# A transformer tower: the attention output projection in three passes of split values and weights, and other places for a few buffers

## The diff under test

The output projection takes its two operands split into an f32r part and the rest, in three matmuls for each one of before. ScalarE copies the attention output out of PSUM as `OTh`, VectorE writes the rest `OTl`. Once per layer ScalarE copies the weight to `Woh` and GpSimd subtracts it, in the place of the loaded weight, to `Wol`. To make room, the third block of P, its transposed copy and `qz`, which only global steps use, get tensors of their own that lie in the place of `W1h`; `bias` lies in the place of `xnh` and `xnl`; and some scratch tiles of the embedding and the final restore move from `OT` to `t2`.

```diff
-        Wo = sb("Wo", [P, PAIRS, DIM])
+        Woh = sb("Woh", [P, PAIRS, DIM], f32r)
+        with ExitStack() as raw_weights:
+            Wo = raw_weights.enter_context(nc.sbuf_tensor("Wo", [P, PAIRS, DIM], f32))
+        Wol = sb("Wol", [P, PAIRS, DIM], f32r)
...
+        with ExitStack() as global_only:
+            PrX = global_only.enter_context(nc.sbuf_tensor("PrX", [P, 2, 2, 2, P], f32))
+            PTX = global_only.enter_context(nc.sbuf_tensor("PTX", [P, 2, 2, P], f32))
+            qz = global_only.enter_context(nc.sbuf_tensor("qz", [P, 2, 2, P], f32))
         W1h = sb("W1h", [P, KD, 2 * HID], f32r)
...
-        OT = sb("OT", [P, PAIRS, SEQ])
+        OTh = sb("OTh", [P, PAIRS, SEQ], f32r)
+        OTl = sb("OTl", [P, PAIRS, SEQ], f32r)
...
 # TensorE, out_project
-                    pe.wait_ge(w_o, 16 * (layer + 1))
+                    pe.wait_ge(g_wol, 2 * (layer + 1))
...
                     for m in range(KD):
-                        last = mm(ps[:, m * SEQ:(m + 1) * SEQ], Wo[:, a, m * P:(m + 1) * P], OT[:, a, :],
-                                  start=(a == 0 and m == 0), stop=(a == PAIRS - 1), skip_group_check=True)
+                        to, cols = ps[:, m * SEQ:(m + 1) * SEQ], slice(m * P, (m + 1) * P)
+                        mm(to, Woh[:, a, cols], OTh[:, a, :], start=(a == 0 and m == 0), stop=False,
+                           skip_group_check=True)
+                        mm(to, Woh[:, a, cols], OTl[:, a, :], start=False, stop=False, skip_group_check=True)
+                        last = mm(to, Wol[:, a, cols], OTh[:, a, :], start=False, stop=(a == PAIRS - 1),
+                                  skip_group_check=True)
...
 # ScalarE
+            def evac_o(b, u):
+
+                n = UNITS * b.n_a + u
+                act.wait_ge(pe_o, n + 1)
+                act.wait_ge(pe_wo, b.n_a)
+                f(OTh[:, 2 * u:2 * u + 2, :], O[:, :].rearrange("p (a q) -> p a q", a=2), ACT.Copy).then_inc(a_ot, 1)
+
+            def cut_wo(b):
+
+                layer = 0 if b.a.kind == "G" else b.a.layer + 1
+                act.wait_ge(w_o, 16 * (layer + 1))
+                for x in (slice(0, PAIRS // 2), slice(PAIRS // 2, PAIRS)):
+                    f(Woh[:, x, :], Wo[:, x, :], ACT.Copy).then_inc(a_woh, 1)
...
 # ScalarE, local_step
                 if b.a:
                     evac_q(b, 2)
+                    evac_o(b, 0)
+                    if isinstance(b.a.seq, int) and b.a.seq == 0:
+                        cut_wo(b)
...
                     evac_q(b, 3)
+                    evac_o(b, 1)
...
                     exps(b, 3)
+                    evac_o(b, 2)
...
                     evac_p(b, 3)
+                    evac_o(b, 3)
...
 # VectorE
             def evac_o(b, u):
                 n = UNITS * b.n_a + u
-                dve.wait_ge(pe_o, n + 1)
-                dve.wait_ge(pe_wo, b.n_a)
-                v.tensor_copy(OT[:, 2 * u:2 * u + 2, :], O[:, :].rearrange("p (a q) -> p a q", a=2)).then_inc(v_ot, 1)
+                dve.wait_ge(a_ot, n + 1)
+                v.tensor_tensor(OTl[:, 2 * u:2 * u + 2, :], O[:, :].rearrange("p (a q) -> p a q", a=2),
+                                OTh[:, 2 * u:2 * u + 2, :].bitcast(f32), ALU.subtract).then_inc(v_ot, 1)
...
 # VectorE, local_step
                 if b.a:
-                    evac_o(b, 0)
                     scale_p(b, 1)
                     evac_k(b, 2)
+                    evac_o(b, 0)
...
                     maxima(b, 2)
-                    evac_o(b, 1)
...
                     scale_p(b, 2)
                     evac_k(b, 3)
+                    evac_o(b, 1)
...
-                if b.a:
-                    evac_o(b, 2)
...
                     scale_p(b, 3)
+                    evac_o(b, 2)
...
 # GpSimd
+            def cut_wo(b):
+
+                layer = 0 if b.a.kind == "G" else b.a.layer + 1
+                for i, x in enumerate((slice(0, PAIRS // 2), slice(PAIRS // 2, PAIRS))):
+                    pool.wait_ge(a_woh, 2 * layer + i + 1)
+                    p.tensor_tensor(Wol[:, x, :], Wo[:, x, :], Woh[:, x, :].bitcast(f32), ALU.subtract).then_inc(g_wol, 1)
```

More of the change, by code:

```diff
@@ L143, in tower_kernel @@
         bO = sb("bO", [P, KD])
-        bias = sb("bias", [P, HALF], f32r)
         pick = sb("pick", [P, 6], f32r)
@@ L167, in tower_kernel @@
         kT = sb("kT", [P, 2, 2, SEQ])
-        qz = sb("qz", [P, 2, 2, P])
-        Pr = sb("Pr", [P, 2, 2, 2, 3, P])
+        Pr = sb("Pr", [P, 2, 2, 2, TT, P])
         nm = sb("nm", [P, 2, 8])
@@ L174, in tower_kernel @@
         rr = sb("rr", [P, 2, 8])
-        PT = sb("PT", [P, 2, 2, 3, P])
+        PT = sb("PT", [P, 2, 2, TT, P])
         Vm = sb("Vm", [P, INNER])
-        OT = sb("OT", [P, PAIRS, SEQ])
+        OTh = sb("OTh", [P, PAIRS, SEQ], f32r)
+        OTl = sb("OTl", [P, PAIRS, SEQ], f32r)
         xf = sb("xf", [P, KD, SEQ])
@@ L185, in tower_kernel @@
         bG = sb("bG", [P, MT])
+        with ExitStack() as global_only:
+            bias = global_only.enter_context(nc.sbuf_tensor("bias", [P, HALF], f32r))
         xnh = sb("xnh", [P, KD, SEQ], f32r)
@@ L191, in tower_kernel @@
         emb = [V[:, e, 0:TT * DIM].rearrange("p (t c) -> p t c", c=DIM) for e in range(2)]
-        cen = [xf, OT[:, 0:KD, :]]
+        cen = [xf, t2[:, 0, :].rearrange("p (k q) -> p k q", k=KD)]
         esum = sb("esum", [P, 2, TT])
@@ L202, in tower_kernel @@
         yb = [xf, V[:, 1, 0:KD * SEQ].rearrange("p (k q) -> p k q", k=KD)]
-        yo = [sqF, OT[:, 0:KD, :]]
+        yo = [sqF, t2[:, 1, :].rearrange("p (k q) -> p k q", k=KD)]
         S = ctx.enter_context(nc.psum_tensor("S", [P, 3, 512], f32))
@@ L223, in tower_kernel @@
         w_o, w_1, w_2, w_tab = sem("w_o"), sem("w_1"), sem("w_2"), sem("w_tab")
-        zeroed, tail_zeroed = sem("zeroed"), sem("tail_zeroed")
+        zeroed, tail_zeroed, qz_zeroed = sem("zeroed"), sem("tail_zeroed"), sem("qz_zeroed")
         pe_e, pe_n, pe_y = sem("pe_e"), sem("pe_n"), sem("pe_y")
@@ L233, in tower_kernel @@
         a_xs, a_warm = sem("a_xs"), sem("a_warm")
+        a_woh, a_ot = sem("a_woh"), sem("a_ot")
         a_wh, a_w1h = sem("a_wh"), sem("a_w1h")
@@ L245, in tower_kernel @@
         g_wl, g_w1l = sem("g_wl"), sem("g_w1l")
-        g_root, g_rn = sem("g_root"), sem("g_rn")
+        g_root, g_rn, g_wol = sem("g_root"), sem("g_rn"), sem("g_wol")
         g_add, g_rot = sem("g_add"), sem("g_rot")
@@ L540, in turn_p @@
                         at = (2 * e + x) * P
-                        of = Pr[:, u % 2, e, i, x, :] if i < 2 else Pr[:, u % 2, e, x, 2, :]
+                        of = Pr[:, u % 2, e, i, x, :] if i < 2 else PrX[:, u % 2, e, x, :]
                         last = nc.tensor.transpose(ps[:, at:at + P], of, idf[:, :])
@@ L563, in values @@
                         if b.a.kind == "G":
-                            mm(to[:, P:SEQ], V[:, 0, cols], p[:, 2, :], start=True, stop=False)
+                            mm(to[:, P:SEQ], V[:, 0, cols], PTX[:, a, e, :], start=True, stop=False)
                             last = mm(to[:, P:SEQ], V[:, 1, cols], p[:, 1, :], start=False, stop=True)
@@ L780, in _ @@
             pe.wait_ge(s_const, N_CONST)
-            pe.wait_ge(zeroed, 6)
+            pe.wait_ge(zeroed, 5)
             def turn_norm(s, e):
@@ L905, in exps @@
                             x = 8 + 2 * e + a
-                            last = f(Pr[:, u % 2, e, a, 2, :], S[:, 2, e * SEQ + a * P:e * SEQ + (a + 1) * P], ACT.Exp,
+                            last = f(PrX[:, u % 2, e, a, :], S[:, 2, e * SEQ + a * P:e * SEQ + (a + 1) * P], ACT.Exp,
                                      bias=nm[:, u % 2, i:i + 1], accum_out=rs[:, u % 2, x:x + 1])
@@ L914, in evac_p @@
                     act.wait_ge(pe_o, UNITS * b.n_a + u)
-                    to = PT[:, i, :, 0:2, :] if i < 2 else PT[:, :, :, 2, :].rearrange("p a e k -> p e a k")
+                    to = PT[:, i, :, :, :] if i < 2 else PTX[:, :, :, :].rearrange("p a e k -> p e a k")
                     f(to, T[i % 2][:, :].rearrange("p (e x k) -> p e x k", e=2, x=2), ACT.Copy).then_inc(a_pt, 1)
@@ L1081, in _ @@
             act.wait_ge(pe_n, SEQS)
+            act.wait_ge(qz_zeroed, 1)
             keep_norm(SEQS - 1)
@@ L1194, in scale_p @@
                 for a in range(2):
-                    x = Pr[:, u % 2, :, a, 0:2, :]
+                    x = Pr[:, u % 2, :, a, :, :]
                     v.tensor_tensor(x, x, r[:, :, a, :, None].to_broadcast((P, 2, TT, P)), ALU.mult).then_inc(v_p, 1)
                 if b.a.kind == "G":
-                    x = Pr[:, u % 2, :, :, 2, :]
+                    x = PrX[:, u % 2, :, :, :]
                     v.tensor_tensor(x, x, r[:, :, :, 1, None].to_broadcast((P, 2, 2, P)), ALU.mult).then_inc(v_p, 1)
@@ L1436, in _ @@
             dve.wait_ge(s_const, N_CONST)
-            dve.wait_ge(zeroed, 6)
+            dve.wait_ge(zeroed, 5)
             for row in (0, LOW):
@@ L1477, in _ @@
```

(6 more changed lines are left out.)

## The program it belongs to

```python
# DIM = 256, HEADS = 16, DIM_HEAD = 64, INNER = 1024, WINDOW = 64, DEPTH = 6
out = local_attention(q, k, v)                        # or the causal one, once
out = out.transpose(0, 2, 1, 3).reshape(b, n, INNER)
return out @ Wo                                       # [256, 1024] @ [1024, 256]
...
for i in range(DEPTH):
    x = attn_layer(shift_tokens(x), Wqkv[i], q_scale[i], k_scale[i], Wo[i]) + x
    x = ffn_layer(shift_tokens(x), ln_g[i], ln_b[i], W1[i], b1[i], W2[i], b2[i]) + x
```

## The kernel as it stood

| what | value |
|---|---|
| time, median of 3 runs | 3598.71 us (3593.77 to 3601.21) |
| the profiled execution: its time, its span | 3601.66 us, 3599.7 us |
| TensorE matmul busy (PE) | 3305.1 us, 92% |
| TensorE weight load busy (PEld, overlaps PE) | 2816.3 us, 78% |
| VectorE busy (DVE) | 2586.4 us, 72% |
| ScalarE busy (ACT) | 2180.3 us, 61% |
| GpSimd busy (POOL) | 1761.4 us, 49% |
| granted clock of TensorE, mean | 0.989 |
| chain that ended last, by engine | PE 54%, ACT 20%, DVE 13%, issue 11% |
| its largest line | the output projection, PE S L584, 10% |

### Its profile

One profiled execution on the slowest core, in us unless ns is written; L12 is line 12 of the kernel. 1 busy time (PEld: TensorE's weight loads), 2 busy tenths in 40 slices (PEclk: granted clock), 3 DMA queues, 4 the chain that ended last, 5 costly groups with the idle time before them and its releaser, 6 DMA issues.

```text
span 3599.7 us, 84161 instructions
## 1 busy us (share of the span) xinstructions
PE 3305.1 (92%) x28064; PEld 2816.3 (78%) x28064; DVE 2586.4 (72%) x7191; ACT 2180.3 (61%) x6607; POOL 1761.4 (49%) x1088
## 2 busy tenths in 40 slices
PE   3888888899999999999999999999999999999997
PEld 2666666688888888878888788888788887888886
DVE  6555455777777777777777877777777777777774
ACT  2555555665666665666666666656565656665653
POOL 6111113655555555565545555555564546655450
PEclk9999999999999999999999999999999999999999
DMA  4000001000010000001000100001000001000001
GB/s 108 4 4 3 6 15 31 31 2 0 0 40 13 25 1 0 18 24 36 1 0 0 41 29 9 0 0 30 23 25 1 0 0 40 29 9 0 0 0 48
DMA packets 45091, 58.36 MB, mean 16 GB/s; under 512 B 15632, under 2 KB 32012, under 8 KB 44696
## 3 DMA queue, kind: packets, MB, share of 16 engines
q1 hardware_dynamic: 43288, 50.78, 4.6%
q0 software_dynamic: 1536, 4.20, 0.4%
HBM read 50.77 MB, written 4.19 MB: 15 GB/s over the span
## 4 chain that ended last, share of the span: by engine, by line
PE 54%; ACT 20%; DVE 13%; issue 11%; ACTq 1%; DMA 0%; DVEq 0%; POOL 0%; POOLq 0%; SPq 0%
PE S L584 10%; PE A L459 6%; PE A L642 5%; PE A L461 5%; PE A L460 5%; ACT L921 3%; PE O L562 3%; DVE t L1218 3%; PE T L479 3%; ACT PT L916 3%; ACT Pr L899 3%; DVE qr L1214 2%; ACT Pr L902 2%; PE T L542 2%; PE S L630 2%
## 5 line engine op out<-in xcount | busy, mean ns | idle before, releaser
L1505 POOL TENSOR_TENSOR qr<-qr,t 128x512 f32<-128x512 f32 x448 | 593.8, 1326 | 1103.1 <-DVE t L1218 1103.1
L899 ACT ACTIVATE Pr<-Pr,nm 128x128 f32<-128x128 f32 x1536 | 594.6, 390 | 336.5 <-DVE nm L1172 336.5
L459 PE MATMUL A<-Wh,xsh 128*128 128x512 f32 x1344 | 579.4, 431 | 14.5 <-DVE xT L1305 12.8
L461 PE MATMUL A<-Wh,xsl 128*128 128x512 f32 x1344 | 533.6, 397 | 0.0
L460 PE MATMUL A<-Wl,xsh 128*128 128x512 f32 x1344 | 533.2, 397 | 0.0
L1514 POOL TENSOR_TENSOR rn<-ssq,minus_half 128x32 f32<-128x32 f32 x96 | 520.7, 5424 | 0.0
L1526 POOL TENSOR_TENSOR qr<-qr,rn 128x512 f32<-128x512 f32 x384 | 439.1, 1175 | 7.5
L584 PE MATMUL S<-OT,Wo 128*128 128x256 f32 x1792 | 415.3, 380 | 6.0 <-DVE G L1283 5.2
L916 ACT ACTIVATE PT<-T 128x512 f32<-128x512 f32 x480 | 261.7, 594 | 248.6 <-PE T L542 247.5
L1214 DVE TENSOR_TENSOR qr<-raw,tab 128x512 f32<-128x512 f32 x448 | 375.7, 839 | 13.1 <-ACT raw L845 12.6
L1196 DVE TENSOR_TENSOR Pr<-Pr,rr 128x512 f32<-128x512 f32 x448 | 373.9, 875 | 7.7
(11 more groups left out here) (147 smaller groups left out, 8019.6 us busy)
## 6 DMA issues: line engine op xcount, KB each, us to landing
Wraw<-in_l_wqkv SPq DMA_DIRECT2D x72, 256.0 KB, 2.9
W1raw<-in_l_w SPq DMA_DIRECT2D x6, 1364.0 KB, 5.8
Wo<-in_l_wo SPq DMA_DIRECT2D x6, 1024.0 KB, 5.6
W<-in_l_w SPq DMA_DIRECT2D x6, 640.0 KB
kept<-hT SPq DMA_DIRECT2D x8, 256.0 KB, 2.5
qr<-kept SPq DMA_DIRECT2D x1, 2048.0 KB, 7.8
tab<-in_tab_l SPq DMA_DIRECT2D x6, 256.0 KB, 3.2
Wraw<-in_wq SPq DMA_DIRECT2D x4, 256.0 KB, 5.9
```

Of the source, the lines that this page charges most:

```text
L459: mm(ps[:, :], xsh[:, k, toks], Wh[:, k, kind, cols], start=(k == 0 and b.q.kind == "L"), stop=False)
L461: last = mm(ps[:, :], xsl[:, k, toks], Wh[:, k, kind, cols], start=False, stop=(k == KD - 1))
L899: last = f(x, x, ACT.Exp, bias=nm[:, u % 2, i:i + 1], scale=-1.0, accum_out=rs[:, u % 2, i:i + 1])
L1505: p.tensor_tensor(chunk(slot), chunk(slot), t2[:, slot % 2, :], ALU.add).then_inc(g_add, 1)
```

## Expected

The prediction took TensorE to bound the end of each body, running without a gap. It summed 3598.7 + 249 + 29 + 17 = 3894 us, said 3885 us since some ScalarE terms should vanish, range 3840 to 3920 us.

## On the chip

About level: a run takes 0.16% more time than it did.

The kernel after takes 3604.58 us (median of 20 runs, 3600.97 to 3607.88) against 3598.43 us before (20 runs): a ratio of 1.0016 with a 95% interval of 1.0010 to 1.0023, or 6.2 us more. The profiled execution took 3606.88 us, its span 3605.1 us.

A forecast was written before the change was run, and what follows sets the result against it.

The forecast's parts named there:

- 32 float32 matmuls of 0.216 us per sequence become 96 passes of 0.118 us: Output projection on TensorE: 6.91 us per sequence becomes 11.36 us, 4.45 us more, 249 us over all sequences.
- all 56 sequences pay it in full: End of each body on TensorE: 48 local and 8 global sequences add 249 us, all where nothing else waits.
- ScalarE's copy of the first unit, ahead of the Gelu table load: Unit 0 before the second value product: one copy takes 0.60 us, so 48 sequences pay about 29 us.
- units 1 to 3: Later units of a body: projections or the longer passes hide both ScalarE's output copy and VectorE's subtraction.
- The weight's split: Once in each of seven layers, ahead of the Gelu table load: two double-width ScalarE copies, 1.2 us each, 17 us in all.
- GpSimd's part: GpSimd's subtractions for the weight's split: should hide, with no time added to the sum.
- The moved buffers change nothing: Buffers relocated to make room: no effect on the time.
- The way to no loss that was named: ScalarE and VectorE run ahead, TensorE's 295 us of waits shrink by 249, time near 3600 us; within 0.2%: chance 0.02.

## Review

### Why the prediction was wrong

The main cause of the measured 6.2 us: the change takes matmul time away and gives it back through the work of splitting, ScalarE's above all, that stands in front of TensorE. With three f32r passes in the place of each float32 matmul and nothing split, the kernel before took 3555.72 us against 3599.31 us, 43.6 us less. The split of the weight costs 24.3 us (the kernel after without it in the local layers was that much shorter), and the copies of the attention output on ScalarE, with their subtraction, cost 29.4 us (the kernel after without them). -43.6 + 24.3 + 29.4 is 10.1 us; 6.2 were measured, and the four us between lie inside the intervals of some 6 us to either side. The plainest sight of it is the steady body, that of the third to sixth sequence of a layer, at a granted clock of 1.00 in all these kernels: 60.00 us before, 58.74 with the passes alone, 59.20 after. Each part holds what the granted clock of TensorE made of it elsewhere, and that was not tried by itself: the mean was 0.988 to 0.990 in the runs of the kernel before, 0.984 to 0.985 with the passes alone and 0.981 to 0.984 after.

- **The step that failed: 32 float32 matmuls of 0.216 us per sequence become 96 passes of 0.118 us, 4.45 us more for each of 56 sequences, 249 us in all.** There are 16. The profile counts 1792 records on the line of the float32 product, and the program has 8 x 2 x 56 = 896 products: each float32 matmul is recorded as two. The prediction took records for matmuls and then multiplied them by the three passes of the code. With the right count a sequence goes from 16 x 0.432 = 6.91 us to 48 x 0.117 = 5.62 us, 1.29 us less. Both unit prices had been read rightly, the one of before as the price of a record; the largest term had the wrong sign. The Trainium skill's page "FP8 and Floating Point Precision", under "TensorE Precision Notes", says that a true FP32 product takes four passes through the array. The trace comes near it: 0.432 us are 3.7 times the 0.117 us of one f32r pass.
- **The step that all 56 sequences pay it in full.** They don't. With the passes alone, the third to sixth sequences of a layer went from 60.00 to 58.74 us and the first of layers 1 to 5 from 59.97 to 58.72 us, at a granted clock of 1.00 in both kernels. The 8 global bodies fell by 0.46 us each, the second of a layer by nothing (60.79 and 60.85 us), the eighth by 0.22 us. Full in all 56 bodies, the saving would have been 72 us; 43.6 came. In the global bodies the granted clock took back most of what is missing: the three with the same mean in both kernels got 0.9 to 1.3 us shorter, one in which the mean went from 0.98 to 0.95 only 0.34 us. In the second bodies TensorE's wait for VectorE's `xT` grew, in the third layer from 1.05 to 2.15 us, and in three of the eighth bodies TensorE came to wait 3.0 to 3.6 us for GpSimd. Of the missing 28 us at most some 14 are the clock's, an estimate: in the profiled executions the mean fell from 0.989 to 0.985, which over 3555 us of nothing but matmuls would cost that much.
- **ScalarE's copy of the first unit, ahead of the Gelu table load, is paid by TensorE at the second value product: the mechanism was right.** The wait grew from 0.35 to 0.83 us, and with this one copy moved to VectorE it was 0.37 us, the body 58.72 us in the place of 59.20, and the kernel 18.6 us shorter than after. The term was 0.60 us for a copy; it is 0.48 us, the distance between the starts of copies in a row, since they overlap. The Trainium skill's page "ScalarE: Activation LUTs", under "What ACT_TABLE_LOAD costs", gives an overlap of about 93 ns for activations back to back. Here a copy of 0.59 us is followed by the next one after 0.48 us, an overlap of 0.11 us. That the prediction's 29 us are near the 29.4 us that all the copies cost is luck: 10.8 of these came from what it held to be hidden or did not price, units 1 to 3, the subtraction and the copies in global bodies.
- **The weight's split was put at 17 us and costs 24.3 us.** ScalarE's part is 2.00 us in front of the same table load (2.4 were estimated). The first body of a layer is 3.1 us over a steady one, in layer 0 4.5 us over its length without the split, and the second body loses 0.8 us as well. GpSimd's part, two subtractions of together some 5 us, was said to hide. It did not in layer 0's first body, where TensorE waited 2.83 us for its result; elsewhere no such wait shows, and what else it costs was not separated.
- **"The moved buffers change nothing"** was not tried by itself. The three measured parts add up to more than the whole and leave no cost for it to explain, within their intervals.
- **The way to no loss that was named, waits swallowing the 249 us, is not what happened.** There was nothing to swallow, and TensorE's waits in a steady body grew, from 1.97 to 2.45 us.

### What to carry to other kernels

Check a count of records against the loops of the program before pricing anything with it: busy time per line stays right when a program's matmul is two records, but a price "per matmul" times a count from another place does not. Three f32r passes cost less on TensorE than one float32 matmul (5.62 against 6.91 us per sequence), and what decides is who makes the halves, and when: a 0.48 us copy was paid in full because it stood ahead of a table load in a stretch where TensorE waits for ScalarE, and cost next to nothing on the engine that had room there. In a pipeline of equal bodies, the length of one body tells a bound apart far better than the whole time does, as long as bodies of the same granted clock are compared, and a saving is priced by kinds of body: the 1.3 us of the steady one did not come in the second and eighth of a layer.

### What the runs showed of the hardware that had not been expected

A float32 matmul of 256 columns with 128x128 weights shows as two records 0.216 us apart, each with a weight load of its own (the counts of matmuls and weight loads are equal, 28064 before and 28960 after), while an f32r matmul of the same shape is one record, 0.117 us from the next. Third to sixth bodies repeat to 0.04 us within one execution, so a change of half a microsecond can be read from a single trace. And the chain of waits of the whole run can move from one engine to another (TensorE 54% before, 31% after, with 26% "issue" and 20% GpSimd) while the body is still paced by TensorE: with the passes alone GpSimd had the same share, 19%, in bodies 0.46 us shorter. Such a share, with that much "issue" beside it, did not show a bound of the steady body, though three of the eighth bodies did wait for GpSimd. Last, the granted clock was lower with the three passes in, 0.984 to 0.985 against 0.988 to 0.990, and why is open. What it costs shows within the kernel before: two global bodies with the same work took 69.20 us at 0.95 and 68.60 us at 0.98.
